# Local attention after a prenorm: GpSimd multiplies the rotation's tables by the query and key scales

### What is the reference?

```python
q = l2norm(q) * qs
k = l2norm(k) * ksc
q = q * cos * scale + rotate_half(q) * sin * scale
k = k * cos / scale + rotate_half(k) * sin / scale
...
x = _layernorm(L0_attn_x)
out = L0_attn_x + attention(x) + local_transformer(x)   # DEPTH = 2, 8 heads of 64, window 64
```

### What was edited?

The four multiplies of each layer move from VectorE's program into GpSimd's, to the same place in the task list, the first `f_q` of the layer. GpSimd waits for the tables and scales to be loaded; VectorE waits until all four multiplies are done.

```diff
@@ GpSimd's program
+            def turned_tables(l):
+
+                pool.wait_ge(rope_in[l], 16)
+                pool.wait_ge(scales_in[l], 16)
+                for kind in range(4):
+                    g.tensor_tensor(rope_t[:, kind], rope_t[:, kind],
+                                    scales[:, l, kind:kind + 1, :].broadcast_to([P, TILES, HEAD]), ALU.mult).then_inc(tables, 1)
+
...
                 elif kind in ("f_q", "f_k"):
                     c = kind[2]
                     s = "qk".index(c)
+                    if i == 0 and kind == "f_q" and task[2] == 0:
+                        turned_tables(task[1])
@@ VectorE's program
-            def turned_tables(l):
-
-                dve.wait_ge(rope_in[l], 16)
-                dve.wait_ge(scales_in[l], 16)
-                for kind in range(4):
-                    v.tensor_tensor(rope_t[:, kind], rope_t[:, kind],
-                                    scales[:, l, kind:kind + 1, :].broadcast_to([P, TILES, HEAD]), ALU.mult).then_inc(tables, 1)
-                dve.wait_ge(tables, 4 * (l + 1))
-
...
                     if i == 0 and kind == "f_q" and t == 0:
-                        turned_tables(l)
+                        dve.wait_ge(tables, 4 * (l + 1))
```

### Where does the old version spend its time?

One profiled execution on the slowest core, in us unless ns is written; L12 is line 12 of the kernel. 1 busy time (PEld: TensorE's weight loads), 2 busy tenths in 40 slices (PEclk: granted clock), 3 DMA queues, 4 the chain that ended last, 5 costly groups with the idle time before them and its releaser, 6 DMA issues.

```text
span 352.6 us, 11457 instructions; the slowest of 8 cores (350.6 to 352.6 us)
## 1 busy us (share of the span) xinstructions
PE 332.0 (94%) x4586; PEld 254.7 (72%) x4586; DVE 298.6 (85%) x853; ACT 200.3 (57%) x363; POOL 130.9 (37%) x137
## 2 busy tenths in 40 slices
PE   8879988889999999899999999899999999899993
PEld 3566766776687758786788877776888777776871
DVE  4799998998898999969988799799788998778464
ACT  3957666364668827346587753344776673544640
POOL 5066786000486770000887630001887710000100
PEclk9989999999999999999999999999999999999997
DMA  7994000000000060011000013000000021010000
GB/s 196 282 301 108 3 3 2 5 2 2 2 3 2 1 164 5 3 30 35 0 3 2 3 32 79 3 2 2 2 3 3 3 58 52 31 33 2 2 2 30
DMA packets 5443, 13.15 MB, mean 37 GB/s; under 512 B 784, under 2 KB 1424, under 8 KB 5136
## 3 DMA queue, kind: packets, MB, share of 16 engines
q1 hardware_dynamic: 5392, 12.43, 13.0%
HBM read 8.18 MB, written 0.52 MB: 25 GB/s over the span
## 4 chain that ended last, share of the span: by engine, by line
PE 64%; DVE 26%; issue 5%; POOL 3%; ACT 1%; DVEq 0%; POOLq 0%; ACTq 0%
PE bank L1301 7%; PE bank L1177 7%; PE bank L1170 7%; PE bank L1269 6%; PE bank L1172 6%; PE bank L1171 6%; DVE bank L1013 4%; PE bank L1316 3%; DVE below L1034 3%; PE bank L1363 3%; PE bank L1289 3%; DVE scratch L1071 2%; PE bank L1401 2%; PE bank L1264 2%; PE bank L1162 2%
## 5 line engine op out<-in xcount | busy, mean ns | idle before, releaser
L778 POOL TENSOR_SCALAR ssc<-ss 128x8 f32<-128x8 f32 x32 | 12.7, 398 | 141.9 <-DVE ss L1078 141.3
L1013 DVE CUSTOM_DVE_ANT_0 bank<-bank,const_tables 128x128 f32<-128x128 f32 (+3 forms) x128 | 58.3, 528 | 0.8 <-PE bank L1224 0.8
L780 POOL TENSOR_TENSOR rnorm<-ssc,minus_half 128x8 f32<-128x8 f32 x32 | 53.9, 1683 | 2.7
L855 ACT ACTIVATE probs<-bank 128x512 f32<-128x512 f32 (+1 forms) x96 | 43.0, 536 | 7.0 <-PE bank L1273 6.8
L1269 PE MATMUL bank<-of_pair 64*128 64x384 f32 (+3 forms) x384 | 44.0, 347 | 0.0
L1301 PEld LDWEIGHTS bank<-Va,probs 128*64 128x64 f32 x1280 | 39.3, 138 | 4.8 <-issue 4.3
L1301 PE MATMUL bank<-Va,probs 128*64 128x65 f32 x1280 | 42.2, 224 | 0.0
L862 ACT ACTIVATE lprobs<-bank 128x512 f32<-128x512 f32 x32 | 17.4, 595 | 37.7 <-PE bank L1289 37.7
L1269 PEld LDWEIGHTS bank<-of_pair 64*128 64x128 f32 x384 | 30.8, 187 | 1.1
L892 ACT ACTIVATE scratch<-bank 128x512 f32<-128x512 f32 x32 | 19.4, 606 | 16.4 <-PE bank L1172 10.6
L1170 PE MATMUL bank<-Lqkv_hi,shifted_hi 128*128 128x512 f32 x48 | 23.1, 482 | 4.0 <-DVE Lqkv_lo L975 3.9
(11 more groups left out here) (148 smaller groups left out, 857.5 us busy)
## 6 DMA issues: line engine op xcount, KB each, us to landing
V_shifted<-Vf SPq DMA_DIRECT2D x4, 520.0 KB, 4.6
V_shifted<-Vf SPq DMA_DIRECT2D x4, 390.0 KB, 6.3
Wqkv_raw<-in_W_qkv SPq DMA_DIRECT2D x6, 256.0 KB, 7.6
Lqkv_raw<-in_wqkv SPq DMA_DIRECT2D x6, 256.0 KB, 9.5
x_res<-in_x SPq DMA_DIRECT2D x4, 256.0 KB, 2.9
rope_t<-in_rope SPq DMA_DIRECT2D x2, 512.0 KB, 7.0
Lw_raw<-in_w SPq DMA_DIRECT2D x2, 341.0 KB, 10.2
Wout_raw<-in_W_out SPq DMA_DIRECT2D x2, 256.0 KB, 8.5
```

The costliest lines, as they stand in the source:

```text
L780: g.tensor_tensor(rnorm[s][:, :], ssc[:, :], minus_half[:, :], ALU.pow).then_inc(rnorm_ready.sem, 1)
L855: psum.raise_read(a.activation(probs[j][:, at:at + n], psum.bank(i, task, (u, j))[:, 0:n], ACT.Exp, scale=float(HEAD) ** -0.5), i, task, ( ...
L1013: ins = v.tensor_tensor_reduce(psum.bank(i, task, (u, j))[:, at:at + n], psum.bank(i, task, (u, j))[:, at:at + n], future[:, SEQ - n:SEQ], ...
```

### How long did it take before?

| what | value |
|---|---|
| median of 3 runs | 355.08 us (355.0 to 377.94) |
| profiled execution, its own time | 354.75 us |
| its span on the slowest core | 352.6 us |
| spans of the eight cores | 350.6 to 352.6 us |
| TensorE matmul busy | 332.0 us, 94% |
| VectorE (DVE) busy | 298.6 us, 85% |
| ScalarE (ACT) busy | 200.3 us, 57% |
| GpSimd (POOL) busy | 130.9 us, 37% |
| chain that ended last | PE 64%, DVE 26%, issue 5%, POOL 3% |

### Faster or slower?

About level: a run takes 0.19% less time than it did.

The changed kernel took 354.23 us (median of 20 runs, 353.24 to 355.26), the kernel before 354.91 us (20 runs). The ratio is 0.9981 with a 95% interval of 0.9973 to 0.9989: 0.7 us faster, far inside 2%. The execution that was profiled took 355.26 us, the slowest of the 20, so its trace shows the costs of the change rather larger than usual.

A forecast was written before the change was run, and what follows sets the result against it. VectorE was taken to set the pace where the change acts, and TensorE, 94% busy, to carry the time further on. The terms summed as 355.1 + 0.45 - 1.0 = 354.5 us; predicted 354.6 us, between 353.5 and 356.1 us.

The forecast's parts named there:

- the gain of the second layer: Second layer: VectorE saves the 1.43 us of its four multiplies, of which about 1.0 us reaches the end.
- lose 0.45 us: First layer, before the rotation: VectorE is freed for 1.43 us but waits for GpSimd's tables and loses about 0.45 us.
- Tables were predicted near 16.9 us: First layer: GpSimd's multiplied tables are ready near 16.9 us, after 2.9 us of multiplying and starting.
- a handover of 0.2 us: First layer: tables ready near 16.9 us, handed over near 17.1 us, where VectorE began the rotation at about 16.65 us.
- the landing: First layer: the loaded tables land near 13.9 us, from 4.9 plus 9.0 us.
- A slice: First layer: GpSimd takes 0.65 us for each 128x256 slice and 0.3 us for starting, 2.9 us in all.
- TensorE takes over: Behind the second layer's multiplies: TensorE takes over soon, so about 1.0 us of VectorE's 1.43 us reaches the end.
- the tables would be ready long ahead: Second layer: load issued at 124.5 us lands within 9.0 us, GpSimd is idle, tables ready some 30 us early.

### Why was the prediction right, and what it missed?

The prediction of 354.6 us met 354.23 us, and the direction and the order of size were right. The closeness is in part luck: one term was missing, worth 0.35 us by the times of the runs and 0.70 us by the traces, and the gain of the second layer was put about twice as high as the traces show, so that two errors of opposite sign nearly cancelled.

**The main cause.** The net gain of 0.7 us is the sum of a loss of about 0.6 us in the first layer, a gain of about 0.6 us in the second, and a gain of about 0.7 us that comes from VectorE's program being shorter. With GpSimd multiplying the second layer's tables only, the kernel was 0.62 us faster than with both layers moved (0.19 to 0.91): that is what the move costs in the first layer. With GpSimd multiplying the first layer's tables only, it was 0.96 us slower than with both (0.65 to 1.22): that is what the move gains in the second layer. Their sum is -0.34 us; the change measured -0.69 us on the same chip. The rest of -0.35 us (-0.77 to +0.15, so not clear of zero by the times alone) is what is left for the third term, which the traces put at -0.70 us: two stops, 0.40 us each in place of 0.04, in VectorE's issue, at 221 and 301 us, that are gone from the changed kernel. The trace of the changed kernel, its slowest execution, weighs the parts otherwise (+1.03, -0.52, -0.70 us and some -0.2 us at the end). What speaks for the traces is that the step of the second layer is 0.51 to 0.62 us in all five kernels in which GpSimd multiplies its tables, and that the second layer alone, 1.32 us below before, less the 0.70 us of the stops leaves 0.62 us. So read, the sum is +0.62 - 0.62 - 0.70 = -0.70 us, against -0.69 us measured; the kernel with the first layer alone, at +0.27 us (-0.05 to +0.53) where this gives -0.08, fits it least.

**First layer: the prediction had VectorE wait for GpSimd about as long as it had worked, and lose 0.45 us.** Right in mechanism; the size holds at the rotation itself and not for what reaches the end. Tables were predicted near 16.9 us and the rotation, after a handover of 0.2 us, near 17.1 us; on core 0 GpSimd was done at 16.87 us and the rotation began at 16.90, so the handover costs 0.03 us. But the landing was put at one time, 13.9 us, and it spreads: GpSimd began at 12.8 to 15.3 us, so that core 4 began its rotation at 18.35 us. A slice took 0.74 us in the median, not 0.65, and one or two of the four up to 1.3, so that four took 3.0 to 3.9 us, not 2.9. The mean delay at the rotation was 0.49 us. What was not foreseen is that it grows to 0.83 us by 51 us, on the cores where TensorE, idle for longer (3.32 us, 2.68 before, on core 0), then ran for longer at 1.2 GHz: it grew on the five cores whose granted share of 17 to 30 us fell by 0.13, and on no other by more than 0.02 us. The last 0.2 us of the 1.03 us is one core whose clock fell for 20 us later on. With the first layer's multiply left out altogether the kernel was 1.75 us faster than the changed one, which confirms that GpSimd's work behind the landing is in the chain.

As to the price of one slice, the Trainium skill, in "GPSIMD Engine Reference", section 3.1, gives a two-input elementwise operation on GpSimd about 2.6 cycles an element and almost twice VectorE's time for 2,048 elements. The trace comes near that: 0.73 us against VectorE's 0.42 us for 256 elements, about 1.75 times.

**Second layer: the prediction took 1.43 us off VectorE, of which 1.0 us reaches the end because TensorE takes over.** The 1.43 us is right (1.44 us at the rotation of the queries). The 1.0 us fits the difference between the runs (0.96 us), but the traces show 0.51 to 0.62 us in five kernels, and the reason that was given is wrong: most of the loss, 0.73 us in the mean of the cores, is gone at the very next rotation, 3 us later, where VectorE waits 0.83 us for ScalarE, whose squares stand behind 2.74 us of exponentials, and the rest by 172 us. From there to 220 us the delay stays the same, so TensorE takes nothing. That the tables would be ready long ahead was right: GpSimd multiplied them between 129 and 137 us and then idled for some 33 us.

**The missing term.** The prediction put nothing for the length of VectorE's program. The term can't be read from the busy times; it stands in the chain of waits of the kernel before, as "issue" of 0.40 us behind a wait that was met, where 0.04 us is usual. That it belongs to the place in the program and not to the work was shown from both sides. The kernel before with only redundant waits added lost both stops; the changed kernel with redundant waits added until its VectorE program was as long as before, 1089 instructions, got both back, at 222 and 301 us. The stops are 256 instructions apart. With either half of the change the same place falls ahead of an instruction that pauses anyway, and 0.09 us of the first 0.36 us is left. The Trainium skill, in "Runtime: NRT & Kernel Launch", section "Instruction fetch mechanics", says that each engine's instruction memory is refilled in blocks of 16 KiB, 256 instructions, and calls the cost of crossing a boundary mostly hidden. The spacing agrees with the trace; the cost here is 0.36 us where it meets a chain on VectorE. The trace also has a packet of instructions on DMA queue 14 that starts 1.04 to 1.29 us after the beginning of every one of the sixteen stops of the kernel before. So the stop goes together with a fetch; that the crossing causes it is likely and not shown, and it is not a wait for that packet, which starts when the stop is over.

### What carries over to other kernels?

Moving work to an idle engine pays where its input is ready long before and its output is needed late; where the input lands just before the use, the slower engine's whole duration goes into the chain. When a change is worth less than 0.5%, compare the start times of one recurring instruction in both traces from end to end: steps far away from the edit show what is not due to the edit's work, as instructions that shift can gain or lose some tenths of a us by their place alone. A kernel that is only padded with met waits tests this, but the padding has a price of its own. Here moving the second layer alone, 1.3 us below the kernel before, was better than the full change by 0.62 us (0.19 to 0.91).

### What did the runs show of the hardware?

VectorE can stand still for 0.36 us at a fixed place in its program, here behind instructions 704 and 960, in kernels whose work differs; a shift by five or ten instructions hides it, as then other instructions stand at the place that have slack. Waits that are met are not free in VectorE's program: ten of them, which compile to five instructions, cost 0.56 us (first layer, on all eight cores, in both padded kernels) to 0.60 us (second layer) where they stand in the chain, 0.11 to 0.12 us an instruction, and nothing where VectorE is held up by something else (second layer of the padded changed kernel). The last multiply of GpSimd is handed over to VectorE in 0.03 us. On GpSimd four equal multiplies took 3.0 to 3.9 us in the first layer, right behind the landing and amid the other loads, with one or two of the four at 0.9 to 1.3 us and the others near 0.74, and 2.8 us in the second. Loads ran beside both, but more in the first: 289 GB/s with the DMA engines busy for 99% of 13 to 17 us, 154 GB/s and 70% from 131 to 134 us (core 0 of the changed kernel). Whether the traffic or the fresh landing makes them slower wasn't tried.
